# Where the relative bias of the max pass is added: VectorE with an fp32 copy, or TensorE with the fp16 parts

## The chip, the cores and the metric

The kernel runs on all eight cores of one Trainium2 chip. Two cores share a batch element of the input; each takes every second token as its queries. The metric is the device time of the slowest core in microseconds (us). Of a core's engines the text speaks of TensorE (PE in the profile; PEld is its weight load), VectorE (DVE), ScalarE (ACT), GpSimd (POOL) and SyncE (SP, which issues the DMAs).

## The reference

`x` is 4 x 2048 x 256; there are 16 heads of 16 dimensions and a bias table of 499 rows by 16 heads.

```
xn = layernorm(x)
q, k, v = split_heads(xn @ Wq + bq), ...             # 16 heads x 16
energy = q k^T
rel = clip(pos_q - pos_k + 2047, 0, 498)
energy += bias_table[rel]                            # per head
att = softmax(energy / (sqrt(256) * clip(temperature, 0.1, 10)))
attn_out = (att v) @ Wp + bp
ffn_out = gelu(xn @ binarize(w1)^T + b1) @ binarize(w2)^T + b2
out = x + attn_out + ffn_out
```

Since `rel` is clipped, the bias is the same number for all pairs but those of an early query with a late key. The kernel takes that number off the table, and adds what is left only in those tiles.

## The kernel before

A core holds 1024 queries of its own (two chunks of 512, `c` = 0 and 1) and 2048 keys. A *round* `h` is one head with one query chunk, so there are 32 rounds; head `n` is rounds 2n and 2n+1. Queries and keys are kept in stacks: 48 rows (high and low fp16 parts of 16 dimensions) at partition 0 for one half of the keys and at partition 64 for the other.

**Max pass.** For the softmax each query needs the largest score over all keys. A round has 16 *units*: key pair 0 or 1, query tile `s` = 0 to 3, half 0 or 1, in that order from slow to fast. In `max_unit` TensorE multiplies 128 queries with 512 keys (L506) into one of three PSUM banks (`MAX_BANKS`); in `reduce_unit` VectorE takes the maximum of each row (L925). A bank is used again when the unit three places before is done (`max_slot`). Units 8 to 11 of a round with `c` = 0 (key pair 1, `s` below 2) are the **near units**, four a head and 64 in all, named below s0H0, s0H1, s1H0 and s1H1. Only there the bias varies. VectorE adds it from `bias_max`, an fp32 copy that is read in reverse, writes the sum back to PSUM, and takes the maximum in the same instruction (L922, shown as CUSTOM_DVE with an instruction that reads the accumulator behind it).

**Score pass.** When a round's maxima are known they are split in two fp16 parts, turned by TensorE, and put as two more rows beside the queries, so that the score product (L527, keys by queries, 50 rows) yields scores less the maximum. Two key tiles, one of each half, make one exponential of 128 x 1024 on ScalarE (L724). Where the bias varies (`near` in `scores`, key tiles 6 and 7 of a round with `c` = 0), two products of the diagonal matrix `flip16` with `bias_exp`, the fp16 high and low parts of the bias, are added to the score in PSUM (L534). `times_v` (L550) multiplies four tiles of exponentials with V, four at a time in columns of the array.

**The order.** No engine plans its work at run time: `schedule()` writes one list, `STEPS`, sorted by due times, and each engine goes through it. Two units are one step, a round is 8 steps, and a round's exponentials lie 5.5 steps behind its last unit. So the near units of head n fall on the same steps as the near score tiles of head n - 1. Between them stand, in some rounds, the feed-forward's hidden products (`hidden`, L589 and L590; ScalarE's gelu at L760 empties the same banks as the exponentials), its output products (`ffn_out`, L600 and L601, which wait for GpSimd's split at L1153), and in round 0 the value products (`values`, L484).

**The bias.** GpSimd scales the table into `bias32` (L1083) and splits it into `bias16` (L1089 to L1091). SyncE stores both to DRAM and loads each head's part back, one row shifted by one element per partition: `load_bias` into `bias_max` (640 KB a head), `load_bias16` into `bias_exp` (256 KB a head), both with two buffers. For head 0 this happens between the loads of the first stacks (`load_first`), for later heads at the step "bias" of `STEPS`, 9 steps before the head's first unit.

Of the kernel before, what the change touches and what calls it, by code (L numbers as in the profile page):

```python
# [10 lines left out]
ALU = mybir.AluOpType  # L11
# [8 lines left out]
P = 128  # L20
BATCH, TOKENS, EMB = 4, 2048, 256
HEADS = 16
# [22 lines left out]
SLOTS = 3  # L45
HIGH_AT = {"q": 0, "k": 1}

TAB = 768
NEAR = 384
VARIED = 256  # L50
WIDE = CHUNK + P
X_SCALE = 2.0 ** 11
TOP = 2.0 ** 12

# [121 lines left out]
def build(nc, x, wq, bq, wk, bk, wv, bv, wp, bp, tab, temperature, w1t, b1, w2t, b2, out):  # L176
    with ExitStack() as ctx:
        def sb(name, shape, dt=F32):
            return ctx.enter_context(nc.sbuf_tensor(name, shape, dt))

        def sem(name):
            return ctx.enter_context(nc.semaphore(name))

        bias32_dram = nc.dram_tensor("bias32_dram", [HEADS, 2, TAB], F32).ap()
        bias16_dram = nc.dram_tensor("bias16_dram", [HEADS, 4, NEAR], F16).ap()


        ident = sb("ident", [P, P])
        ident16 = sb("ident16", [P, P], F16)
        flip16 = sb("flip16", [P, P], F16)  # L190
        fold16 = sb("fold16", [P, VCOLS], F16)
        all_ones = sb("all_ones", [P, P])
        scale = sb("scale", [P, 1])
# [50 lines left out]

        q_stack = sb("q_stack", [P, SLOTS, OWN], F16)
        k_stack = sb("k_stack", [P, SLOTS, OWN], F16)
        bias_max = sb("bias_max", [P, 2, 2, WIDE])
        bias_exp = sb("bias_exp", [P, 2, 4, 2 * P], F16)
        exps = sb("exps", [P, RING, CHUNK])
        att = early[:, 0:CHUNK]  # L250
# [18 lines left out]

        room = exps[:].rearrange("p r c -> p (r c)")  # L270
        tab_in = room[0:HEADS, 0:2 * VARIED].rearrange("h (o w) -> h o w", o=2)
        bias32 = room[0:HEADS, 2 * VARIED:2 * VARIED + 2 * TAB].rearrange("h (o w) -> h o w", o=2)
        bias16 = room[0:HEADS, 4 * TAB:4 * TAB + 2 * NEAR].bitcast(F16).rearrange("h (o a w) -> h o a w", o=2, a=2)

        ps = ctx.enter_context(nc.psum_tensor("ps", [P, 8, CHUNK], F32))

# [7 lines left out]
        bound_ready, bound_spread = sem("bound_ready"), sem("bound_spread")  # L284
        inverse_ok, factors_ok, v_factor_ok = sem("inverse_ok"), sem("factors_ok"), sem("v_factor_ok")
        w_high_ok, w_split = sem("w_high_ok"), sem("w_split")
        bias_made, bias_stored, bias16_stored = sem("bias_made"), sem("bias_stored"), sem("bias16_stored")

        var_ok, std_ok, rstd_ok, xn_ok = sem("var_ok"), sem("std_ok"), sem("rstd_ok"), sem("xn_ok")
        x_turned, xt_high_ok, xt_low_ok = sem("x_turned"), sem("xt_high_ok"), sem("xt_low_ok")  # L290
# [2 lines left out]

        first_loaded = [sem(f"first_loaded{f}") for f in range(3)]
        stack_loaded = [sem(f"stack_loaded{s}") for s in range(SLOTS)]
        bias_loaded = [sem(f"bias_loaded{s}") for s in range(2)]
        bias16_loaded = [sem(f"bias16_loaded{s}") for s in range(2)]
        unit_ready, unit_done = sem("unit_ready"), sem("unit_done")
        peak_ok, peak_split = sem("peak_ok"), sem("peak_split")
# [22 lines left out]
        def head_round(h):  # L322
            return h // QCHUNKS, h % QCHUNKS

        @block.sync
        def _(sp):
# [9 lines left out]
            def load_first(i):  # L336

                what, c = EARLY[i]
                sp.wait_ge(part_ok, i + 1)
                tokens = slice(c * CHUNK, (c + 1) * CHUNK)  # L340
                for half in range(2) if what == "q" else (c // QCHUNKS,):
                    cols = slice((c % QCHUNKS) * CHUNK, (c % QCHUNKS + 1) * CHUNK)
                    dst, part = (q_stack[:, 0, cols], q_part) if what == "q" else (k_stack[:, 0, cols], k_part)
                    load_rows(dst, HALF * half, part[0:HDIM, 0, :, tokens], HIGH_AT[what], first_loaded[FIRST_OF[i]])
# [21 lines left out]
            def load_stack(n):  # L366

                at_least(sp, part_ok, len(EARLY) if n < HEADS // KT else len(EARLY) + len(LATE))
                if n >= SLOTS:
                    sp.wait_ge(ring_taken, EXP_DONE[TILES * QCHUNKS * (n - SLOTS + 1) - 1])  # L370
                slot, j, ch = n % SLOTS, n // (HEADS // KT), HDIM * (n % (HEADS // KT))
                for half in range(2):
                    for part, dst, tokens in ((q_part, q_stack[:, slot, :], slice(0, OWN)),
                                              (k_part, k_stack[:, slot, :], slice(half * OWN, (half + 1) * OWN))):
                        load_rows(dst, HALF * half, part[ch:ch + HDIM, j, :, tokens],
                                  HIGH_AT["q" if part is q_part else "k"], stack_loaded[slot])

            def load_bias(n):

                if n >= 2:  # L380
                    sp.wait_ge(unit_done, MAX_DONE[QCHUNKS * UNITS * (n - 2) + 2 * TPC + 3])
                near = bias32_dram[n]
                sp.dma_start(bias_max[:, n % 2], bass.AP(tensor=near.tensor, offset=near.offset,
                                                         ap=[[1, P], [TAB, 2], [1, WIDE]])).then_inc(bias_loaded[n % 2], 16)

            def load_bias16(n):

                if n >= 2:
# [16 lines left out]
            sp.wait_ge(consts_ok, CONSTS)  # L405
            load_first(0)
            load_first(1)
            sp.wait_ge(bias_made, 1)
            sp.dma_start(bias32_dram, bias32).then_inc(bias_stored, 16)
            load_first(2)  # L410
            sp.wait_ge(bias_stored, 16)
            load_bias(0)
            for i in range(3, len(EARLY)):
                load_first(i)
            sp.wait_ge(bias_made, 2)
            sp.dma_start(bias16_dram.rearrange("h (o a) w -> h o a w", o=2), bias16).then_inc(bias16_stored, 16)
            load_stack(1)
            sp.wait_ge(bias16_stored, 16)
            load_bias16(0)

            sp.dma_start(bp_row, row_on_all(bp)).then_inc(rows_loaded, 16)
            for kind, args in STEPS:
                if kind == "stack":
                    load_stack(*args)
                elif kind == "bias":
                    load_bias(*args)
                    load_bias16(*args)
                elif kind == "turn":
                    load_peak(args[1])
# [9 lines left out]
        def _(pe):  # L439
# [48 lines left out]
            def max_slot(place):  # L488

                at_least(pe, unit_done, place - 2)  # L490
                return MAX_BANKS[place % 3]

            def max_unit(place, u):

                h, pair, s, half = unit_of(u)
                n, c = head_round(h)
                if n == 0:

                    needs = {(0, 0): 0, (0, 1): 1, (1, 0): 2}.get((c, pair))
                    if needs is not None and s == half == 0:  # L500
                        pe.wait_ge(first_loaded[needs], 16 * FIRST_LOADS[needs])
                elif u % (QCHUNKS * UNITS) == 0:
                    pe.wait_ge(stack_loaded[n % SLOTS], 16 * STACK_LOADS * ((n - 1) // SLOTS + 1))
                queries = slice((TPC * c + s) * P, (TPC * c + s + 1) * P)
                rows = slice(HALF * half, HALF * half + SROWS)
                pe.matmul(ps[:, max_slot(place), :], q_stack[rows, n % SLOTS, queries],  # L506
                          k_stack[rows, n % SLOTS, pair * CHUNK:(pair + 1) * CHUNK],
                          start=True, stop=True).then_inc(unit_ready, 1)

            def ring_slot(place):  # L510

# [290 lines left out]
        def _(dve):  # L802
# [106 lines left out]

            def reduce_unit(place, u):  # L910
                h, pair, s, half = unit_of(u)
                n, c = head_round(h)
                dve.wait_ge(unit_ready, place + 1)
                src = ps[:, MAX_BANKS[place % 3], :]
                into = peaks[:, h % 2, s, 2 * pair + half:2 * pair + half + 1]
                if c == 0 and s < 2 and pair == 1:

                    dve.wait_ge(bias_loaded[n % 2], 16 * (n // 2 + 1))
                    top = P * s + CHUNK - 1
                    stop = top - CHUNK  # L920
                    near = bias_max[:, n % 2, half, top:(stop if stop >= 0 else None):-1]
                    dve.tensor_tensor_reduce(out=src, in0=src, in1=near, scale=1.0, scalar=-3.0e38,  # L922
                                             op0=ALU.add, op1=ALU.max, accum_out=into).then_inc(unit_done, 1)
                else:
                    dve.tensor_reduce(into, src, AX.X, ALU.max).then_inc(unit_done, 1)  # L925

            def take_peak(h):
                dve.wait_ge(unit_done, MAX_DONE[UNITS * (h + 1) - 1])
# [108 lines left out]
        def _(pool):  # L1037
# [12 lines left out]

            pool.memset(all_ones[:, :], 1.0)
            pool.memset(zero_col[:, :], 0.0)
            for m in (ident, ident16, flip16):
                pool.memset(m[:, :], 0.0)
            pool.memset(bias32[:, :, VARIED:TAB], 0.0)
            pool.memset(bias16[:, :, :, VARIED:NEAR], 0.0)
            link(pool.memset(fold16[:, :], 0.0))
            for m in (ident, ident16):
                pool.affine_select(out=m[:, :], in_=m[:, :], compare_op=ALU.not_equal, fill=1.0, base=0,
                                   pattern=[[-1, P]], channel_multiplier=1).then_inc(ident_ok, 1)  # L1060
            pool.affine_select(out=flip16[:, :], in_=flip16[:, :], compare_op=ALU.not_equal, fill=ONE, base=1 - P,
                               pattern=[[1, P]], channel_multiplier=1).then_inc(ident_ok, 1)
            for g in range(P // VCOLS):
                ins = pool.affine_select(out=fold16[:, :], in_=fold16[:, :], compare_op=ALU.not_equal, fill=1.0,
                                         base=-VCOLS * g, pattern=[[-1, VCOLS]], channel_multiplier=1)
                link(ins)
# [8 lines left out]
                pool.memset(v_ones[:, :, :, HDIM:VCOLS], 1.0).then_inc(v_ones_ok, 1)  # L1075
                pool.wait_ge(v_ones_ok, 1)

            near, rest = bias32[:, :, 0:VARIED], tab_in

            def scale_bias():  # L1080

# [116 lines left out]
                    add_bv(args[1])  # L1198


IDENTS, CONSTS = 3, 2


# [36 lines left out]
```

## Time and profile before

| | |
|---|---|
| time, median of 3 runs | 474.3 us (473.88 to 476.5) |
| profiled execution, span of its slowest core (core 4) | 472.9 us; the page gives no other time of it |
| spans of the eight cores | 468.9 to 472.9 us |
| TensorE busy | 434.2 us, 92% |
| VectorE busy | 380.7 us, 80% |
| ScalarE busy | 352.6 us, 75% |
| GpSimd busy | 202.0 us, 43% |
| granted clock of TensorE, mean of core 4 | 0.993 |

TensorE's products are pipelined and their ends are modelled, so its busy time overlaps itself; what a product costs is read from the start of the next one. The chain that ended last is followed back from the last instruction to what released it, so each of its pieces is time that nothing else hid. An idle time in a row belongs to the engine that waited, and the name behind the arrow is what ended it.

### The profile page before, as it was taken

The numbers are of one execution on the slowest core, as the hardware profiler recorded it, in microseconds if no ns is written. First come the engines' busy times: TensorE is split into PE (matmuls) and PEld (weight loads), VectorE is DVE, ScalarE is ACT, GpSimd is POOL, SyncE is SP. The second block draws the span as 40 slices with busy tenths as digits, with TensorE's granted clock in tenths as the row PEclk, the third lists the DMA queues.
The fourth block names the chain that finished last, engine by engine and source line by source line (L and its number), as shares of the span: only waits on it lengthen the run. The fifth ranks groups of instructions, "written<-read, shape, count | busy, mean of one in ns | idle before, by whom it ended". The sixth has DMA issues, their size and how long they took to land.

```text
span 472.9 us, 8367 instructions; the slowest of 8 cores (468.9 to 472.9 us)
## 1 busy us (share of the span) xinstructions
PE 434.2 (92%) x2924; PEld 138.6 (29%) x2924; DVE 380.7 (80%) x818; ACT 352.6 (75%) x377; POOL 202.0 (43%) x288
## 2 busy tenths in 40 slices
PE   0387998999999999999999999999999999999996
PEld 0233642222223222253223222222222222223534
DVE  1976868999996987958996978999999999999123
ACT  3466667878788889846788889878878787878480
POOL 8148166222222594846222684852222222223252
PEclk9998998999999999999999999999999999999999
DMA  6913423231314122140313131232231413100002
GB/s 174 271 36 86 73 44 71 78 79 34 90 23 91 24 68 45 35 78 2 91 31 83 23 89 25 36 78 44 70 72 41 90 26 90 23 2 1 2 1 89
DMA packets 26777, 28.51 MB, mean 60 GB/s; under 512 B 5376, under 2 KB 19456, under 8 KB 26736
## 3 DMA queue, kind: packets, MB, share of 16 engines
q1 hardware_dynamic: 26736, 27.99, 26.7%
q8 instruction: 23, 0.38, 0.3%
q14 instruction: 18, 0.15, 0.1%
HBM read 20.36 MB, written 1.20 MB: 46 GB/s over the span
## 4 chain that ended last, share of the span: by engine, by line
PE 53%; DVE 38%; issue 4%; ACT 3%; DMA 2%; SPq 1%; ACTq 0%
DVE peaks L925 32%; PE ps L550 14%; PE ps L506 13%; PE ps L527 6%; PE ps L462 4%; PE ps L534 3%; PE ps L484 3%; PE ps L600 2%; DMA bqk_col<-in_bk 2%; PE ps L620 2%; PE ps L589 2%; PE ps L601 1%; PE ps L590 1%; ACT exps L724 1%; PE ps L560 1%
## 5 line engine op out<-in xcount | busy, mean ns | idle before, releaser
L724 ACT ACTIVATE exps<-ps,exp_scale 128x1024 f32<-128x1024 f32 x256 | 272.4, 1112 | 69.8 <-PE ps L527 47.9
L925 DVE TENSOR_REDUCE peaks<-ps 128x1 f32<-128x512 f32 x448 | 281.9, 680 | 23.1 <-PE ps L506 21.9
L506 PE MATMUL ps<-k_stack,q_stack 48*128 48x512 f16 x512 | 164.9, 386 | 6.6 <-DVE peaks L925 3.2
L527 PE MATMUL ps<-q_stack,k_stack 50*128 50x512 f16 x512 | 147.7, 382 | 2.0 <-ACT q_part L695 0.7
L550 PE MATMUL ps<-exps,v_ones 128*32 128x512 f32 x1024 | 136.4, 605 | 0.0
L1143 POOL TENSOR_SCALAR peak_rest<-peak 128x4 f32<-128x4 f32 x32 | 7.1, 222 | 205.0 <-DVE peak L930 205.0
L506 PEld LDWEIGHTS ps<-k_stack,q_stack 48*128 48x128 f16 x512 | 41.3, 93 | 170.9 <-DVE peaks L925 137.6
L922 DVE CUSTOM_DVE_ANT_0 ps<-ps,bias_max 128x512 f32<-128x512 f32 x64 | 43.5, 702 | 19.5 <-PE ps L506 19.5
L1117 POOL TENSOR_TENSOR early<-early 128x512 f16<-128x512 f32 x32 | 37.1, 1159 | 2.5
L1048 POOL TENSOR_TENSOR early<-early,zero_col 128x512 f16<-128x512 f32 x32 | 33.3, 1039 | 11.4 <-DVE x_in L949 7.7
L527 PEld LDWEIGHTS ps<-q_stack,k_stack 50*128 50x128 f16 x512 | 30.5, 94 | 17.3 <-ACT exps L724 6.3
L550 PEld LDWEIGHTS ps<-exps,v_ones 128*32 128x32 f32 x1024 | 20.1, 108 | 29.8 <-issue 29.8
L731 ACT ACTIVATE early<-ps 128x512 f32<-128x512 f32 x32 | 19.2, 600 | 3.5 <-PE ps L550 3.5
L534 PE MATMUL ps<-bias_exp,flip 128*128 128x128 f16 (+1 forms) x128 | 21.7, 251 | 0.0
L446 PE MATMUL ps<-ident,early 128*128 128x128 f32 x32 | 6.0, 351 | 14.8 <-ACT early L677 14.8
L1153 POOL TENSOR_TENSOR hid_parts<-early,hid_parts 128x512 f16<-128x512 f32 x16 | 18.5, 1155 | 1.3
L1098 POOL TENSOR_TENSOR k_part<-qk_val,k_part 128x512 f16<-128x512 f32 x8 | 9.7, 1217 | 19.2 <-DVE k_part L841 17.4
L1048 POOL TENSOR_TENSOR hid_parts<-early,zero_col 128x512 f16<-128x512 f32 x16 | 16.6, 1039 | 1.3
L1151 POOL TENSOR_TENSOR early<-early,hid_inverse 128x512 f32<-128x512 f32 x16 | 16.6, 1039 | 0.0
L560 PEld LDWEIGHTS ps<-fold,early 128*128 128x128 f16 x256 | 8.5, 96 | 26.1 <-DVE peaks L925 24.3
L600 PE MATMUL ps<-sign,hid_parts 128*128 128x256 bf16 x64 | 14.5, 273 | 0.7 <-issue 0.6
L601 PE MATMUL ps<-sign,hid_parts 128*128 128x256 bf16 x64 | 14.4, 273 | 0.0
(136 smaller groups left out, 389.1 us busy)
## 6 DMA issues: line engine op xcount, KB each, us to landing
bias_max<-bias_dram SPq DMA_DIRECT2D x16, 640.0 KB, 4.7
bias_exp<-bias_dram SPq DMA_DIRECT2D x16, 256.0 KB, 4.2
x_in<-in_x SPq DMA_DIRECT2D x4, 512.0 KB, 9.7
q_stack<-q_part SPq DMA_DIRECT2D x30, 64.0 KB, 2.3
k_stack<-k_part SPq DMA_DIRECT2D x30, 64.0 KB, 2.3
k_stack<-k_part SPq DMA_DIRECT2D x34, 32.0 KB, 2.0
q_stack<-q_part SPq DMA_DIRECT2D x34, 32.0 KB, 2.0
hid_parts<-in_w1t SPq DMA_DIRECT2D x1, 1024.0 KB, 7.0
```

The lines of the kernel that those rows point to most:

```text
L506: pe.matmul(ps[:, max_slot(place), :], q_stack[rows, n % SLOTS, queries], k_stack[rows, n % SLOTS, pair * CHUNK:(pair + 1) * CHUNK], start ...
L527: last = pe.matmul(ps[:, bank + b, :], k_stack[rows, n % SLOTS, i * P:(i + 1) * P], q_stack[rows, n % SLOTS, c * CHUNK:(c + 1) * CHUNK], s ...
L534: last = pe.matmul(ps[:, bank + b, 0:width], flip16[:, :], bias_exp[:, n % 2, 2 * half + part, 2 * P - width:2 * P], start=False, stop=par ...
L550: last = pe.matmul(ps[g * VCOLS:(g + 1) * VCOLS, ATT_BANK, :], v_ones[:, key_tile, n, :], exps[:, tile % RING, :], start=quad == 0, stop=q ...
L600: pe.matmul(dst, hid_high[:, m, cols], sign2[:, m, :], start=m == 0, stop=False)
L601: last = pe.matmul(dst, hid_low[:, m, cols], sign2[:, m, :], start=False, stop=m == HT - 1)
L724: act.activation(exps[:, at:at + len(tiles), :], ps[:, bank:bank + len(tiles), :], ACT.Exp, scale=exp_scale[:, 0:1]).then_inc(ring_taken, 1)
L731: act.activation(att, ps[:, ATT_BANK, :], ACT.Copy).then_inc(att_copied, 1)
L922: dve.tensor_tensor_reduce(out=src, in0=src, in1=near, scale=1.0, scalar=-3.0e38, op0=ALU.add, op1=ALU.max, accum_out=into).then_inc(unit_ ...
L925: dve.tensor_reduce(into, src, AX.X, ALU.max).then_inc(unit_done, 1)
L1048: return pool.tensor_tensor(to, what, zero_col[:, 0:1].to_broadcast([P, what.shape[1]]), ALU.add)
L1117: pool.tensor_tensor(att_parts[:, 1, :], att, att_parts[:, 0, :], ALU.subtract).then_inc(att_split, 1)
```

## The change

The fp32 copy of the bias in DRAM and in SBUF, its memset, its store and its 16 loads are gone. In `max_unit` a near unit is followed by two products of a new diagonal matrix `one16` with the high and the low part in `bias_exp`, read in reverse and added in PSUM; TensorE waits for the load of `bias_exp` there, and tells VectorE after the second of them. VectorE takes all maxima with the plain instruction. On the SP queue the order of the early loads changes, and GpSimd builds `one16` beside the other diagonals (`IDENTS` is 4).

```
-            def load_bias(n):
-
-                if n >= 2:
-                    sp.wait_ge(unit_done, MAX_DONE[QCHUNKS * UNITS * (n - 2) + 2 * TPC + 3])
-                near = bias32_dram[n]
-                sp.dma_start(bias_max[:, n % 2], bass.AP(tensor=near.tensor, offset=near.offset,
-                                                         ap=[[1, P], [TAB, 2], [1, WIDE]])).then_inc(bias_loaded[n % 2], 16)
...
             load_first(1)
-            sp.wait_ge(bias_made, 1)
-            sp.dma_start(bias32_dram, bias32).then_inc(bias_stored, 16)
             load_first(2)
-            sp.wait_ge(bias_stored, 16)
-            load_bias(0)
-            for i in range(3, len(EARLY)):
-                load_first(i)
             sp.wait_ge(bias_made, 2)
             sp.dma_start(bias16_dram.rearrange("h (o a) w -> h o a w", o=2), bias16).then_inc(bias16_stored, 16)
-            load_stack(1)
+            load_first(3)
             sp.wait_ge(bias16_stored, 16)
             load_bias16(0)
+            for i in range(4, len(EARLY)):
+                load_first(i)
+            load_stack(1)
...
-                    load_bias(*args)
                     load_bias16(*args)
...
-                pe.matmul(ps[:, max_slot(place), :], q_stack[rows, n % SLOTS, queries],
-                          k_stack[rows, n % SLOTS, pair * CHUNK:(pair + 1) * CHUNK],
-                          start=True, stop=True).then_inc(unit_ready, 1)
+                bank = max_slot(place)
+                near = c == 0 and s < 2 and pair == 1
+                last = pe.matmul(ps[:, bank, :], q_stack[rows, n % SLOTS, queries],
+                                 k_stack[rows, n % SLOTS, pair * CHUNK:(pair + 1) * CHUNK],
+                                 start=True, stop=not near)
+                if near:
+
+                    pe.wait_ge(bias16_loaded[n % 2], 16 * (n // 2 + 1))
+                    top, width = P * s, (2 - s) * P
+                    for part in range(2):
+                        what = bias_exp[:, n % 2, 2 * half + part, 2 * P - 1:(top - 1 if top else None):-1]
+                        last = pe.matmul(ps[:, bank, CHUNK - width:CHUNK], one16[:, :], what,
+                                         start=False, stop=part == 1)
+                last.then_inc(unit_ready, 1)
...
-                if c == 0 and s < 2 and pair == 1:
-
-                    dve.wait_ge(bias_loaded[n % 2], 16 * (n // 2 + 1))
-                    top = P * s + CHUNK - 1
-                    stop = top - CHUNK
-                    near = bias_max[:, n % 2, half, top:(stop if stop >= 0 else None):-1]
-                    dve.tensor_tensor_reduce(out=src, in0=src, in1=near, scale=1.0, scalar=-3.0e38,
-                                             op0=ALU.add, op1=ALU.max, accum_out=into).then_inc(unit_done, 1)
-                else:
-                    dve.tensor_reduce(into, src, AX.X, ALU.max).then_inc(unit_done, 1)
+                dve.tensor_reduce(into, src, AX.X, ALU.max).then_inc(unit_done, 1)
...
-            pool.memset(bias32[:, :, VARIED:TAB], 0.0)
             pool.memset(bias16[:, :, :, VARIED:NEAR], 0.0)
...
+            pool.affine_select(out=one16[:, :], in_=one16[:, :], compare_op=ALU.not_equal, fill=ONE, base=0,
+                               pattern=[[-1, P]], channel_multiplier=1).then_inc(ident_ok, 1)
```

## Rows read from the trace of the kernel before

**Rows 1.** The page's chain that ended last: shares by engine, then by line.
```profile
PE 53%; DVE 38%; issue 4%; ACT 3%; DMA 2%; SPq 1%; ACTq 0%
DVE peaks L925 32%; PE ps L550 14%; PE ps L506 13%; PE ps L527 6%; PE ps L462 4%; PE ps L534 3%; PE ps L484 3%; PE ps L600 2%; DMA bqk_col<-in_bk 2%; PE ps L620 2%; PE ps L589 2%; PE ps L601 1%; PE ps L590 1%; ACT exps L724 1%; PE ps L560 1%
```

**Rows 2.** That chain in order of time, 119 to 142 us (start, us, what).
```profile
119.19 0.37 PE ps L506
...
129.96 0.33 PE ps L506
...
141.71 0.37 PE ps L506
```

**Rows 3.** Busy time of each engine in one near stage.
```profile
125.75:130.32 4.57, 4.57 (x32) 1.31 (x30) 3.53 (x11) 2.70 (x3) 0.00 (x0) 1.00 0.51 144
```

**Rows 4.** VectorE's timeline, same stage (start, us, instruction; idle before it, releaser).
```profile
125.75 0.68 DVE L922 CUSTOM_DVE_ANT_0 ps<-ps,bias_max 128x512 f32<-128x512 f32 x1
...
127.50 0.70 DVE L922 CUSTOM_DVE_ANT_0 ps<-ps,bias_max 128x512 f32<-128x512 f32 x1 [0.32 <-PE ps L506]
...
130.32 1.89 DVE L925 TENSOR_REDUCE peaks<-ps 128x1 f32<-128x512 f32 x3 [0.62 <-PE ps L506]
```

**Rows 5.** TensorE's timeline, same stage (start, us, product; x2 is two merged).
```profile
126.00 0.39 PE L506 MATMUL ps<-k_stack,q_stack 48*128 48x512 f16 x1
126.00 0.39 PE L527 MATMUL ps<-q_stack,k_stack 50*128 50x512 f16 x1
126.32 0.28 PE L534 MATMUL ps<-bias_exp,flip 128*128 128x128 f16 x2
126.54 0.39 PE L527 MATMUL ps<-q_stack,k_stack 50*128 50x512 f16 x1
...
127.08 0.39 PE L506 MATMUL ps<-k_stack,q_stack 48*128 48x512 f16 x2
127.30 0.38 PE L527 MATMUL ps<-q_stack,k_stack 50*128 50x512 f16 x1
127.61 0.39 PE L534 MATMUL ps<-bias_exp,flip 128*128 128x256 f16 x2
127.94 0.39 PE L527 MATMUL ps<-q_stack,k_stack 50*128 50x512 f16 x1
```

**Rows 6.** Near stage of head 8: chain, TensorE's timeline, its weight loads.
```profile
254.25 0.22 PE ps L590
...
258.50 0.39 PE L506 MATMUL ps<-k_stack,q_stack 48*128 48x512 f16 x2
...
259.03 0.09 PEld L527 LDWEIGHTS ps<-q_stack,k_stack 50*128 50x128 f16 x1 [0.44 <-ACT early L760]
```

**Rows 7.** Near stage of head 6: timelines of GpSimd and TensorE.
```profile
202.13 1.15 POOL L1153 TENSOR_TENSOR hid_parts<-early,hid_parts 128x512 f16<-128x512 f32 x1
...
203.38 0.27 PE L600 MATMUL ps<-sign,hid_parts 128*128 128x256 bf16 x1 [0.63 <-issue]
```

**Rows 8.** Head 0: GpSimd's timeline, DMAs 30 to 60 us (us to landing), chain.
```profile
40.37 1.15 POOL L1091 TENSOR_TENSOR exps<-exps 16x512 f16<-16x512 f32 x1
...
bias_dram<-exps SPq DMA_DIRECT2D x1, 48.0 KB, 2.7
bias_exp<-bias_dram SPq DMA_DIRECT2D x1, 256.0 KB, 5.3
...
50.45 0.32 PE ps L506 x2
```

**Rows 9.** VectorE's groups by line (count, then busy us, mean ns, idle before).
```profile
L925 DVE TENSOR_REDUCE peaks<-ps 128x1 f32<-128x512 f32 x448 | 281.9, 680 | 23.1 <-PE ps L506 21.9
L922 DVE CUSTOM_DVE_ANT_0 ps<-ps,bias_max 128x512 f32<-128x512 f32 x64 | 43.5, 702 | 19.5 <-PE ps L506 19.5
L922 DVE DVE_READ_ACCUMULATOR2_ANT peaks<- 128x1 f32 x64 | 8.9, 139 | 0.0
```

**Rows 10.** The chain at the end: fp32 products of 256 columns.
```profile
460.85 2.80 PE ps L620 x12
```

More of the change, by code:

```diff
@@ L46 @@
 HIGH_AT = {"q": 0, "k": 1}
-TAB = 768
 NEAR = 384
 VARIED = 256
-WIDE = CHUNK + P
 X_SCALE = 2.0 ** 11
@@ L182, in sem @@
             return ctx.enter_context(nc.semaphore(name))
-        bias32_dram = nc.dram_tensor("bias32_dram", [HEADS, 2, TAB], F32).ap()
         bias16_dram = nc.dram_tensor("bias16_dram", [HEADS, 4, NEAR], F16).ap()
@@ L190, in build @@
         flip16 = sb("flip16", [P, P], F16)
+        one16 = sb("one16", [P, P], F16)
         fold16 = sb("fold16", [P, VCOLS], F16)
@@ L246, in build @@
         k_stack = sb("k_stack", [P, SLOTS, OWN], F16)
-        bias_max = sb("bias_max", [P, 2, 2, WIDE])
         bias_exp = sb("bias_exp", [P, 2, 4, 2 * P], F16)
@@ L271, in build @@
         tab_in = room[0:HEADS, 0:2 * VARIED].rearrange("h (o w) -> h o w", o=2)
-        bias32 = room[0:HEADS, 2 * VARIED:2 * VARIED + 2 * TAB].rearrange("h (o w) -> h o w", o=2)
-        bias16 = room[0:HEADS, 4 * TAB:4 * TAB + 2 * NEAR].bitcast(F16).rearrange("h (o a w) -> h o a w", o=2, a=2)
+        near32 = room[0:HEADS, 2 * VARIED:4 * VARIED].rearrange("h (o w) -> h o w", o=2)
+        bias16 = room[0:HEADS, 4 * VARIED:4 * VARIED + 2 * NEAR].bitcast(F16).rearrange("h (o a w) -> h o a w", o=2, a=2)
         ps = ctx.enter_context(nc.psum_tensor("ps", [P, 8, CHUNK], F32))
@@ L286, in build @@
         w_high_ok, w_split = sem("w_high_ok"), sem("w_split")
-        bias_made, bias_stored, bias16_stored = sem("bias_made"), sem("bias_stored"), sem("bias16_stored")
+        bias_made, bias16_stored = sem("bias_made"), sem("bias16_stored")
         var_ok, std_ok, rstd_ok, xn_ok = sem("var_ok"), sem("std_ok"), sem("rstd_ok"), sem("xn_ok")
@@ L295, in build @@
         stack_loaded = [sem(f"stack_loaded{s}") for s in range(SLOTS)]
-        bias_loaded = [sem(f"bias_loaded{s}") for s in range(2)]
         bias16_loaded = [sem(f"bias16_loaded{s}") for s in range(2)]
@@ L911, in reduce_unit @@
                 h, pair, s, half = unit_of(u)
-                n, c = head_round(h)
                 dve.wait_ge(unit_ready, place + 1)
@@ L1052, in _ @@
             pool.memset(zero_col[:, :], 0.0)
-            for m in (ident, ident16, flip16):
+            for m in (ident, ident16, flip16, one16):
                 pool.memset(m[:, :], 0.0)
-            pool.memset(bias32[:, :, VARIED:TAB], 0.0)
             pool.memset(bias16[:, :, :, VARIED:NEAR], 0.0)
@@ L1076, in ones_beside_v @@
                 pool.wait_ge(v_ones_ok, 1)
-            near, rest = bias32[:, :, 0:VARIED], tab_in
+            near, rest = near32, tab_in
             def scale_bias():
@@ L1198, in _ @@
                     add_bv(args[1])
-IDENTS, CONSTS = 3, 2
+IDENTS, CONSTS = 4, 2
 def kernel(L0_attn_x, L0_attn_Wq, L0_attn_bq, L0_attn_Wk, L0_attn_bk, L0_attn_Wv, L0_attn_bv, L0_attn_Wp, L0_attn_bp,
```

## Prediction

> **What bounds the kernel now.** I read the chain that ended last first, by engine and by line: TensorE holds 53% of it and VectorE 38%; VectorE's plain maximum (L925) holds 32%, and its add-and-max (L922), which the change replaces, is not among the lines [rows 1]. Then the same chain in order of time over one head. A head takes 22.5 us in two halves: from 119.19 to 130.3 the chain runs through TensorE, and from there to 141.7 through VectorE's maxima [rows 2]. The reader is to see that the chain changes sides twice a head, so that "the bound" is a matter of the stage.
>
> The four near units of a head lie at the end of the TensorE half. By the order in `STEPS` they stand among the score tiles that take the same bias for the head before: unit s0H0 (query tile 0, half 0), P times V, s0H1, two near score tiles, s1H0, s1H1, two near score tiles, s2H0. I cut that stretch out: VectorE is busy 3.53 of 4.57 us, TensorE all of it [rows 3]. VectorE's own timeline agrees: the add-and-max of s0H0 starts without idle time, that of s1H0 waits 0.32 us for TensorE, and the maximum at the stage's end 0.62 us [rows 4]. So VectorE leaves the stage waiting. The change adds to TensorE here, and takes from VectorE here.
>
> **What a near unit will cost TensorE.** The new pair of products has a twin in the trace: a near score tile is a 50-row product and then two 128-row products of a diagonal matrix with the same fp16 bias parts (L527, L534). By the starts in [rows 5] the product takes 0.32 us (126.00 to 126.32), a pair of 128 columns 0.22 (126.32 to 126.54) and a pair of 256 columns 0.33 (127.61 to 127.94). I take 0.32, 0.22 and 0.32. The pair for query tile 0 has 256 columns, for query tile 1 128.
>
> The pair costs more than itself. Today products of the two halves, which use different rows of the array, run together: s0H1 starts with the first score product at 126.00, and s1H0 and s1H1 are one entry of 0.39 us [rows 5]. A 128-row pair behind each unit ends this.
> - s0H0: the pair, 0.32 us ahead of P times V.
> - s0H1: it and the score product beside it now take 0.32 us; after, 0.32 + 0.32 + 0.32 = 0.96. Plus 0.64.
> - s1H0 and s1H1: the two and the next score product now take 127.08 to 127.61, 0.53 us; after, 0.32 + 0.22 + 0.32 + 0.22 + 0.32 = 1.40. Plus 0.87.
>
> That is 1.83 us a head: 1.08 for the pairs, 0.75 for the lost overlap. TensorE has nothing to hide it behind.
>
> Does each head pay it? Heads 1, 2, 3, 7 and 10 to 15 (ten) show the pattern of [rows 2]: 18.3 us. In heads 4, 5, 8 and 9 the feed-forward's hidden products stand behind s0H0's P times V: there s1H0 and s1H1 start at 258.50 as one entry, and the next score product, at 259.03, waited for ScalarE's gelu (the 0.44 us before its weight load) [rows 6]. After: 258.50 + 0.32 + 0.64 = 259.46, and 1.08 later, at 260.54, that product, 1.51 late: 6.0 us. In head 6 an output product of the feed-forward, behind s1H0, waits 0.63 us for GpSimd's split, which ends at 203.28 [rows 7]. Of 0.32 + 0.64 + 0.22 the wait takes 0.63; s1H1 adds 0.22 and a lost overlap of 0.32: 1.1 us. In head 0 value products stand between the pairs of units, on a chain that is TensorE's (50.45 [rows 8]): 0.32 + 0.64 and 0.32 + 0.44 make 1.7. Sum: 18.3 + 6.0 + 1.1 + 1.7 = 27.1 us.
>
> **What does not pay it back.** VectorE's 64 add-and-max of 702 ns, each with 139 ns to read the accumulator, become maxima of 680 ns [rows 9]: 64 x 22 ns = 1.4 us if the reading overlaps, 64 x 161 ns = 10 us if not. All of it lies where VectorE leaves the stage waiting, so I take 0; it pays only if VectorE were last there. A loss by it is excluded, since the instruction that takes its place is the shorter one. The 16 fp32 loads and the store of the table go; no wait for them is on the chain, so nothing else becomes late in their place: 0. GpSimd drops one memset and writes one more diagonal while the first loads are under way: 0.
>
> **The new wait.** TensorE now waits for the fp16 bias inside the max pass; value products and scores stand behind it in its queue, and VectorE and ScalarE wait for those. For head 0 GpSimd writes the parts until 41.52; the store takes 2.7 us and the load 5.3 us from issue to landing [rows 8]: 49.5, and up to 1.2 later with the issues, against first use at 50.8 (50.45 + 0.32). Covered, barely: 0, with 1 us as the other end. On the SP queue the key and query loads of the last two early chunks now stand behind that store and load, and no longer behind the fp32 ones; they leave about 2 us later than today and land before the units of the second key pair need them: 0. For later heads the load keeps its place in `STEPS`, 13 steps (of 16 a head, so some 18 us) ahead of the near units.
>
> **The unknown.** The new pair reads the bias with step -1. No row shows such a read by TensorE. The lower end is the forward price. For the upper end I take the slowest stream of the trace: an fp32 product of 256 columns is two entries of 2.80 / 12 = 0.23 us [rows 10], where 256 fp16 columns take 0.11 (half of the 0.22 between starts of 512 columns, [rows 6]). A pair of 256 would then cost 0.72 us more, one of 128 0.36 more, a head 2.16, all heads 35 us. I take the forward price, since type and width are those of the twin. It is not below it: the columns are the same.
>
> The Trainium skill, "SBUF — State Buffer", Door 1, in the passage on cachelines, says that accesses within one line of 16 bytes run at full bandwidth; eight fp16 values in reverse order stay in such a line, so by it the step costs nothing and the sum stays. No run here shows it yet.
>
> **The sum.** The profiled execution spans 472.9 us, the only time that the page gives of it; with 27.1 it is 500.0. The median of the runs, 474.3, is 1.4 above that span; I carry this over: 501.
>
> **Rivals.**
> - *The weight loads hide.* A 128-row product with a load of its own starts 0.22 us before the next in the hidden layer [rows 6]. If the diagonal's load hid as well, a product would cost 0.22 and the pairs 0.21 and 0.11: s0H0 0.21; s0H1 0.22 + 0.21 + 0.32 - 0.32 = 0.43; the two of s1 0.22 + 0.11 + 0.22 + 0.11 + 0.32 - 0.53 = 0.45; 1.09 a head, about 17 us, 491. Against it: the twin pairs take 0.11 more than their streams in just this place. The Trainium skill, "TensorE: Matmul & The Clock Gate", Part 2, says that the queue pulls weight loads ahead of running products when they go to the background buffer; by that rule 491 would come. The trace speaks against it here: a pair of 128 columns takes 0.22 us [rows 5].
> - *The reversed read is slow*: 536 at the upper end, 511 if the streams take double (0.64 a head, 10 us).
> - *VectorE is last in the near stage after all* (the other side): TensorE's ends are modelled, and it may have more than 1.8 us of room there. Then the shorter maxima decide, and 1.4 to 10 us come off: 464 to 473. The point is whether VectorE comes out of the stage with work waiting. For it: s0H0 is taken without idle time. Against it: the 0.32 and 0.62 us that follow, and no L922 on the chain.
> - *The new wait decides*: each microsecond that head 0's bias comes after 50.8 is one on the time; 2 us late makes 503.
>
> **Chances.** Forecast, the late first bias included (496 to 506), 76%; hidden loads, or other room on TensorE (482 to 496), 12%; slow read 6%; other side 4%; no visible change 2%. The range that leaves out about 2 in 10 is 488 to 508. Faster by over 0.5% (about what a measurement of this kernel can tell from no change) 4%, within it 2%, slower 94%.
>
> **What would show it.** In the profile after: 128 new entries on TensorE, with 0.32 and 0.22 us from a pair to the next start; no entry with both units of s1; heads of some 24.3 us, with the VectorE half still 11.3; VectorE waiting about 1 us in front of each near unit. I am wrong if the pairs take 0.21 and 0.11 (hidden loads) or beyond 0.5 us (slow read), if TensorE stands still for over 1 us near 50.8, or if the heads last as long as before.

## The result, and the profile after

The changed kernel takes 501.23 us (median of 4 runs, 500.53 to 501.8) against 474.41 us for the kernel before in the same comparison: 1.056 of its time, 95% interval 1.0535 to 1.0582. The prediction was 501. The profiled execution's slowest core spans 499.1 us, 26.2 more than before, where the sum was 27.1; the median lies 2.1 us above the span instead of 1.4, so two misses of just under 1 us cancel in the median: that it came out at 501 to the microsecond is in part luck. Ratios leave out runs in which the cores of a die ran at a lower clock; the medians of the times do not.

The page's chain of the changed kernel, by engine and by line (answers to [rows 1]; L910 is now VectorE's only maximum, L492 the max pass's product, L501 the new pair, L522 the score product, L529 the score tiles' pair, L545 P times V):

```profile
PE 56%; DVE 36%; issue 3%; ACT 2%; DMA 2%; SPq 1%; ACTq 0%
DVE peaks L910 30%; PE ps L492 14%; PE ps L545 13%; PE ps L522 7%; PE ps L529 3%; PE ps L501 3%; PE ps L446 3%; PE ps L468 3%; DMA bqk_col<-in_bk 2%; PE ps L595 2%; PE ps L615 2%; PE ps L584 1%; PE ps L596 1%; PE ps L585 1%; ACT exps L719 1%
```

TensorE's share has grown, and the new line holds 3% of the chain by itself. The same chain in order of time over one head (answers to [rows 2] and [rows 5]; columns: start, us, what):

```profile
99.37 0.37 PE ps L492
...
104.87 0.38 PE ps L492
105.25 0.32 PE ps L501 x2
105.58 0.99 PE ps L545 x8
106.57 0.32 PE ps L492
106.89 0.32 PE ps L501 x2
107.21 0.32 PE ps L522
107.53 0.22 PE ps L529 x2
107.75 0.32 PE ps L522
108.07 0.22 PE ps L529 x2
108.29 0.32 PE ps L492
108.61 0.22 PE ps L501 x2
108.82 0.32 PE ps L492
109.14 0.22 PE ps L501 x2
109.36 0.32 PE ps L522
...
111.96 0.33 PE ps L492
...
112.32 0.47 DVE peaks L910
...
123.71 0.37 PE ps L492
```

Read it against the sum: each near unit's product is followed by its own pair, 0.32 us for 256 columns and 0.22 for 128, and no near unit shares an entry with a score product or with the other half any more. The TensorE half lasts from 99.37 to 112.3, 12.9 us, where it was 11.1; the VectorE half from there to 123.7, 11.4 us as before. The head takes 24.34 us instead of 22.52.

VectorE's timeline in that stage, and its group of maxima (answers to [rows 4] and [rows 9]):

```profile
104.14 2.46 DVE L910 TENSOR_REDUCE peaks<-ps 128x1 f32<-128x512 f32 x4
107.25 0.69 DVE L910 TENSOR_REDUCE peaks<-ps 128x1 f32<-128x512 f32 x1 [0.65 <-PE ps L501]
108.86 1.29 DVE L910 TENSOR_REDUCE peaks<-ps 128x1 f32<-128x512 f32 x2 [0.92 <-PE ps L501]
111.00 0.69 DVE L910 TENSOR_REDUCE peaks<-ps 128x1 f32<-128x512 f32 x1 [0.85 <-PE ps L492]
112.32 1.29 DVE L910 TENSOR_REDUCE peaks<-ps 128x1 f32<-128x512 f32 x2 [0.62 <-PE ps L492]
```
```profile
L910 DVE TENSOR_REDUCE peaks<-ps 128x1 f32<-128x512 f32 x512 | 323.2, 680 | 71.8 <-PE ps L501 39.7 <-PE ps L492 31.6
```

VectorE's own work did get shorter, 377.8 us busy instead of 380.7. The time went into waiting: 71.8 us of idle time in front of its maxima, where the two kinds had 23.1 and 19.5 before, and 39.7 of it ended by the new pair.

### The profile page after: what moved, and what is told of

Same layout as the page of the kernel before. It is cut to its first block, busy times and chain, and to the rows that moved or that the text cites. A ratio compares the mean times of both kernels' runs of the same rounds, so it can differ in the third digit from the quotient of the medians.

```text
span 499.1 us, 8480 instructions; the slowest of 8 cores (496.2 to 499.1 us)
## 1 busy us (share of the span) xinstructions
PE 459.6 (92%) x3052; PEld 149.2 (30%) x3052; DVE 377.8 (76%) x754; ACT 353.3 (71%) x377; POOL 201.2 (40%) x289
## 4 chain that ended last, share of the span: by engine, by line
PE 56%; DVE 36%; issue 3%; ACT 2%; DMA 2%; SPq 1%; ACTq 0%
DVE peaks L910 30%; PE ps L492 14%; PE ps L545 13%; PE ps L522 7%; PE ps L529 3%; PE ps L501 3%; PE ps L446 3%; PE ps L468 3%; DMA bqk_col<-in_bk 2%; PE ps L595 2%; PE ps L615 2%; PE ps L584 1%; PE ps L596 1%; PE ps L585 1%; ACT exps L719 1%
## 5 line engine op out<-in xcount | busy, mean ns | idle before, releaser
L910 DVE TENSOR_REDUCE peaks<-ps 128x1 f32<-128x512 f32 x512 | 323.2, 680 | 71.8 <-PE ps L501 39.7
L492 PE MATMUL ps<-k_stack,q_stack 48*128 48x512 f16 x512 | 170.9, 386 | 7.2 <-DVE peaks L910 3.2
L522 PE MATMUL ps<-q_stack,k_stack 50*128 50x512 f16 x512 | 147.9, 382 | 1.4 <-ACT q_part L690 0.7
L545 PE MATMUL ps<-exps,v_ones 128*32 128x512 f32 x1024 | 136.4, 605 | 0.0
L492 PEld LDWEIGHTS ps<-k_stack,q_stack 48*128 48x128 f16 x512 | 42.6, 93 | 173.9 <-DVE peaks L910 139.4
L522 PEld LDWEIGHTS ps<-q_stack,k_stack 50*128 50x128 f16 x512 | 30.7, 94 | 18.7 <-issue 8.2
L545 PEld LDWEIGHTS ps<-exps,v_ones 128*32 128x32 f32 x1024 | 20.1, 108 | 29.4 <-issue 26.2
L529 PE MATMUL ps<-bias_exp,flip 128*128 128x128 f16 (+1 forms) x128 | 21.7, 251 | 0.0
L501 PE MATMUL ps<-bias_exp,one 128*128 128x256 f16 (+1 forms) x128 | 21.7, 251 | 0.0
L595 PE MATMUL ps<-sign,hid_parts 128*128 128x256 bf16 x64 | 14.5, 273 | 0.1
L755 ACT ACTIVATE early<-ps,b_col,gelu_scale 128x512 f32<-128x512 f32 x16 | 11.6, 773 | 4.1 <-PE ps L585 4.1
## 6 DMA issues: line engine op xcount, KB each, us to landing
hid_parts<-in_w2t SPq DMA_DIRECT2D x1, 1024.0 KB, 11.1
```

Of the source, the lines that this page charges most:

```text
L492: last = pe.matmul(ps[:, bank, :], q_stack[rows, n % SLOTS, queries], k_stack[rows, n % SLOTS, pair * CHUNK:(pair + 1) * CHUNK], start=Tru ...
L501: last = pe.matmul(ps[:, bank, CHUNK - width:CHUNK], one16[:, :], what, start=False, stop=part == 1)
L522: last = pe.matmul(ps[:, bank + b, :], k_stack[rows, n % SLOTS, i * P:(i + 1) * P], q_stack[rows, n % SLOTS, c * CHUNK:(c + 1) * CHUNK], s ...
L529: last = pe.matmul(ps[:, bank + b, 0:width], flip16[:, :], bias_exp[:, n % 2, 2 * half + part, 2 * P - width:2 * P], start=False, stop=par ...
L545: last = pe.matmul(ps[g * VCOLS:(g + 1) * VCOLS, ATT_BANK, :], v_ones[:, key_tile, n, :], exps[:, tile % RING, :], start=quad == 0, stop=q ...
L595: pe.matmul(dst, hid_high[:, m, cols], sign2[:, m, :], start=m == 0, stop=False)
```

## Experiments

The theory: all of the loss is TensorE's time in the near stage, two thirds of it the pairs and one third the overlap that they break; the reversed read, VectorE's shorter maxima, the missing DMAs and the new wait are worth nothing. The rivals are those of the prediction. Ratios are to the kernel before, in the same comparison.

### The read forward

```
-                        what = bias_exp[:, n % 2, 2 * half + part, 2 * P - 1:(top - 1 if top else None):-1]
+                        what = bias_exp[:, n % 2, 2 * half + part, top:2 * P]
```

> The changed kernel, but the new pairs read the bias forward (step 1) instead of in reverse; in the max pass the bias is thus added in the wrong order, all else is the same. Theory (the reversed read costs nothing, the 27 us are the pairs and the lost overlap): 501 us, within 0.5% of the changed kernel. Rival (part of the 27 us is the reversed read): faster than the changed kernel by what the read costs, 496 or below.

Measured: 501.31 us, ratio 1.0548 (1.0519 to 1.0577), against 501.23 and 1.0558. The reversed read costs nothing that this comparison can tell (its interval is about 1.4 us to either side); that rival is out.

### TensorE's half and VectorE's half alone

Without the pairs:

```
-                if near:
-
-                    pe.wait_ge(bias16_loaded[n % 2], 16 * (n // 2 + 1))
...
+                                 start=True, stop=True)
```

> The changed kernel without the new pairs and without TensorE's new wait; the max pass leaves the bias out. What is left of the change: plain maxima on VectorE, no fp32 copy and its loads, the new order of early loads. Theory (VectorE's shorter maxima and the missing DMAs lie off the chain): 474 us, 473 to 475, heads of 22.5 us. Rival (they are worth something that TensorE's pairs outweighed): 464 to 472.

Measured: 475.34 us, ratio 1.0007 (0.9987 to 1.0027). All that the change takes away together, 64 add-and-max, 16 loads of 640 KB and the early store, is worth nothing that shows (the interval is about 1 us to either side). VectorE's timeline shows why: with plain maxima (L902) it ends the near stage with the same 0.62 us of waiting as in [rows 4].

```profile
105.72 1.29 DVE L902 TENSOR_REDUCE peaks<-ps 128x1 f32<-128x512 f32 x2 [0.39 <-PE ps L492]
107.22 0.69 DVE L902 TENSOR_REDUCE peaks<-ps 128x1 f32<-128x512 f32 x1 [0.22 <-PE ps L492]
108.54 1.89 DVE L902 TENSOR_REDUCE peaks<-ps 128x1 f32<-128x512 f32 x3 [0.62 <-PE ps L492]
```

The other half, on the kernel before:

```
+                bank = max_slot(place)
...
+                if near:
+
+                    top, width = P * s, (2 - s) * P
+                    for part in range(2):
+                        what = xt_high[:, 2, 0, 2 * P - 1:(top - 1 if top else None):-1]
+                        last = pe.matmul(ps[:, bank, CHUNK - width:CHUNK], zero16[:, :], what,
+                                         start=False, stop=part == 1)
```

> The kernel before, with VectorE's add-and-max and all its DMAs as they were, and behind each near unit's product two products of a zero matrix with 256 or 128 columns of another fp16 tile, read in reverse: TensorE's half of the change alone, with no new wait. Theory (TensorE's half is the whole of it): 501, 500 to 503. Rival (VectorE's saving was worth 1.4 to 10 us in the changed kernel): 503 to 511. Rival (the new wait or the new order of the loads costs something): below 500.

Measured: 501.86 us, ratio 1.0563 (1.0529 to 1.0597). The pairs alone, with VectorE's long instruction, the fp32 copy and the old order of the loads still there, reproduce the whole loss. The two runs together leave nothing that shows for the other parts of the change.

### What of it is the pairs, and what the overlap

Where the units of both halves follow each other, both products first and then both pairs:

```
+                    held.append((place, u))
...
+                if held and not (kind == "max" and args[1] % 2 and args[1] == held[-1][1] + 1):
+                    add_bias()
```

> The changed kernel, with one edit in the near units: where the units of both halves follow each other on TensorE, both products first, then both pairs. Theory: from the first product of s1 to the score product behind it 0.96 us instead of 1.40, in 14 heads, and 0.87 in head 0; 7 us less: 494 (492 to 496). Rival (the overlap of the two halves is worth nothing, the pairs alone cost the time): 501.

Measured: 493.82 us, ratio 1.0416 (1.0392 to 1.044), against a forecast of 494. The chain of its near stage shows where the 7 us come from (L508 the product, L489 the pair, L533 the score product):

```profile
106.05 0.32 PE ps L508 x2
106.37 0.33 PE ps L489 x4
106.70 0.32 PE ps L533
```

From the first product of s1 to the score product 0.65 us, plus 0.32 for that product: 0.97 instead of 1.40. Both products run in 0.32 us again, which gives back 0.32 us, and four short products behind one change of matrix cost as much as one pair of 256 columns, 0.33 us instead of two times 0.22, which gives back 0.11. The head takes 23.91 us, 0.43 less.

One product instead of two behind each unit (`for part in range(1)`):

> The changed kernel with one product behind each near unit (the high part of the bias) instead of two; the max pass leaves the low part out. Theory: 0.11 us less for each of the two wide and 0.05 for each of the two narrow ones, 0.32 a head, 5 us in all: 496 (494 to 498); the change of matrix and the lost overlap stay. Rival (the pairs' columns are the whole cost): half of the 27 us goes, 488. A clock below full in the near stages, as with pairs of one column, would show as a time above 498.

Measured: 498.05 us, ratio 1.0471 (1.0436 to 1.0506), just above the range's upper edge. The head is 24.01 us, 0.33 less than with pairs, as forecast; the single products hold 0.22 and 0.16 us of the chain where the pairs held 0.32 and 0.22. That makes 5 us over all heads, and the time fell by 3. What differs is the clock: seven of the cores spend one or more stretches of some 3.5 to 7 us at about half of the full clock, core 3 three of them (from about 74.5, 84.5 and 347.5 us), core 1 none.

```profile
core 1: 491.3 us, clock 0.997
...
core 3: 495.6 us, clock 0.985
```

Core 1 has the 5 us: it spans 491.3 us, where the five cores of the changed kernel with that clock (0.997) span 496.2 to 499.1. The rival at 488 is out.

Pairs of one column each:

```
-                        what = bias_exp[:, n % 2, 2 * half + part, 2 * P - 1:(top - 1 if top else None):-1]
-                        last = pe.matmul(ps[:, bank, CHUNK - width:CHUNK], one16[:, :], what,
+                        what = bias_exp[:, n % 2, 2 * half + part, 2 * P - 1:2 * P]
+                        last = pe.matmul(ps[:, bank, CHUNK - 1:CHUNK], one16[:, :], what,
```

> The changed kernel with pairs of one column each, so that the weight loads and the lost overlap stay and the streams go; the bias is added to one column only. Theory: a pair takes some 0.18 us (0.11 beyond its streams, and two short products) instead of 0.32 and 0.22, 0.36 us a head less, 6 us in all: 493 to 497. Rival (the time is in the streamed columns): 474 plus a few us, below 485.

Measured: 512.81 us, ratio 1.0753 (1.0707 to 1.0799): less work, and slower than the changed kernel. Neither theory said that. Its cores differ widely:

```profile
core 1: 491.0 us, clock 0.990
...
core 4: 508.2 us, clock 0.950
```

On core 4 the busy times of three stretches around a near stage tell it (columns: stretch, us, then busy us of PE, PEld, DVE, ACT and POOL, granted clock, DMA share, GB/s):

```profile
100.00:104.80 4.80, 4.78 (x38) 1.33 (x35) 4.73 (x12) 4.04 (x5) 3.09 (x6) 1.00 0.35 70
104.80:109.00 4.20, 4.20 (x29) 1.49 (x28) 3.09 (x6) 2.31 (x3) 0.00 (x0) 0.99 0.02 5
109.00:116.00 7.00, 7.00 (x29) 1.27 (x28) 3.63 (x7) 3.23 (x3) 0.51 (x3) 0.52 0.19 37
```

The granted clock is full until about 109, while the last two near score tiles are still running, and then 0.52, which is about the lower of its two levels (1.2 GHz). So the time of this run doesn't answer the question; the pairs themselves do. At the full clock the chain on core 1 gives each pair 0.13 to 0.14 us, and core 1's head lasts 23.79 us (111.27 to 135.06, the starts of VectorE's half), 0.55 less than with full pairs, where 0.36 was forecast. So the columns are 0.55 of 1.82 us a head, and the change of matrix with the lost overlap is the rest. That holds for what the pairs show; as a time of the whole kernel it wasn't measured undisturbed.

### Is it the place?

The query tiles of the second key pair in reverse order:

```
+    if h and h % QCHUNKS == 0 and pair == 1:
+        s = TPC - 1 - s
```

> The changed kernel with the query tiles of the second key pair taken in reverse order in heads 1 to 15, so that the near units stand behind the near score tiles, at the start of the half in which the chain runs through VectorE. Theory (TensorE has no more than 0.3 us of room in that half, busy 10.96 of 11.25): some 1.3 to 1.9 us a head are still paid, 494 to 502. Rival (only the place beside the near score tiles made the pairs dear): 474 to 485.

Measured: 494.61 us, ratio 1.0396 (1.0357 to 1.0435), the cheapest end of the theory's range. A head takes 23.69 us (98.59 to 122.28 in the chain; L495 the product, L504 the pair, L548 P times V):

```profile
98.59 0.37 PE ps L495
...
108.04 0.32 PE ps L495
108.36 0.22 PE ps L504 x2
108.58 0.99 PE ps L548 x8
...
113.46 0.02 issue
...
122.28 0.37 PE ps L495
```

The chain stays with TensorE up to 113.46, 14.9 us instead of 11.1, and VectorE's half shrinks to 8.8: the near units turned a part of VectorE's half into TensorE's. Of the 1.82 us a head 1.17 are still paid, about the pairs' own 1.08. Leaving the place beside the near score tiles saves 0.65, a little less than the lost overlap of 0.75, and the pairs find almost no free time on TensorE in either half.

### A version that beats both

The near score tiles lose an overlap of the same kind in both kernels: product, pair, product, pair. With both products first, on the kernel before:

```
                 for b, tile in enumerate(tiles):
...
+                    if near:
+                        nears.append((b, half))
+                for b, half in nears:
...
                     for part in range(2):
                         last = pe.matmul(ps[:, bank + b, 0:width], flip16[:, :],
```

> The kernel before, with one edit in the near score tiles: both score products of the two halves first, then both pairs of bias products, so that the products overlap and one matrix serves four products in a row. Theory (lost overlap and the 0.11 us at each change cost the time in the near stage): the first score step of a near stage goes from 1.08 to 0.86 us, the second from 1.50 to 1.07; 0.65 us a head in ten heads, 0.43 in the four with hidden products, 0.2 in head 6, 0.9 at the end: 9 us less, 465 (462 to 469). Rival (VectorE ends the stage as soon as TensorE gets shorter, and nothing is gained): 472 to 474.

Measured: 466.84 us, ratio 0.9837 (0.9818 to 0.9856): 8 us below the kernel before. Its near stage in the chain (L528 the score product, L537 the pairs):

```profile
103.36 0.32 PE ps L506
103.68 0.22 PE ps L528 x2
103.90 0.33 PE ps L537 x4
104.23 0.32 PE ps L506 x2
104.55 0.22 PE ps L528 x2
104.77 0.54 PE ps L537 x4
105.31 0.32 PE ps L506
```

The two score steps take 0.87 and 1.08 us where [rows 5] had 1.08 and 1.50. The head goes from 22.5 to 21.9 us.

Both regroupings on the changed kernel:

> The edits of both other runs on the changed kernel. Theory: 494 less 0.87 us a head in the near score tiles (about 12 us in all): 482 (478 to 485), still slower than the kernel before. Rival (VectorE takes over the stage): 488 or more.

Measured: 480.18 us, ratio 1.0124 (1.0101 to 1.0146). Grouping the units gave 7 us, grouping the score tiles 14 more, and still the bias on TensorE loses against the bias on VectorE. The score tiles give more here than the 8 us on the kernel before: a head goes from 23.91 to 23.07 us, 0.84 less, and there from 22.52 to 21.88, 0.64 less, since there the first score product already ran beside s0H1 ([rows 5]).

Last, the regrouped score tiles with plain maxima and no pairs:

> The near score tiles with both products first, as in the run of 466.8 us, and plain maxima on VectorE with the bias left out of the max pass. It asks whether VectorE's shorter maxima are worth something once TensorE's stage is shorter. Theory (VectorE still waits 0.45 us for TensorE at the stage's end in the run of 466.8): 467, 466 to 468. Rival (they now show): 464 or less.

Measured: 466.23 us, ratio 0.9803 (0.9777 to 0.983), against 466.84 and 0.9837: the intervals overlap, and a plain head lasts 21.88 us in both. Even with TensorE's near stage 0.6 us shorter VectorE's saving isn't worth more than this comparison can tell.

## Why the prediction was right, and where it missed

- **The stage.** "VectorE leaves the stage waiting" was the step on which the sign rested. The run without pairs (1.0007) and the run with pairs alone (1.0563) confirm it from both sides.
- **Prices from the twin.** 0.32 and 0.22 us for the pairs came out to the hundredth. The rival of hidden loads is out. A pair of 128 columns holds the chain for 0.22 us, and four such products in a row (the run with units first) for 0.33, so what is not stream, 0.11 us, is paid once per change from half of the array's rows to all, not once per load. The Trainium skill, "TensorE: Matmul & The Clock Gate", Part 2, has weight loads pulled ahead of running products into the background buffer. The trace agrees for the later of the four loads, and not for the first; whether the 0.11 us are that load or the change of rows itself, no run tells apart.
- **The lost overlap.** 0.75 us a head was argued from two entries that ran together. Regrouping s1H0 and s1H1 gave back 0.43 a head where 0.44 was forecast; 0.32 of that is overlap, and 0.11 one change of rows less. The part at s0H1 had no run of its own.
- **The reversed read.** At the forward price, shown by the forward run: the new products take a mean of 251 ns, and so do the forward-reading ones of the score tiles. The Trainium skill, "SBUF — State Buffer", Door 1, in its passage on cachelines, has accesses to the same 16-byte line run at full bandwidth, and a step of -1 stays in such a line for eight fp16 values. The trace agrees.
- **Heads.** Between the ends of near stages nine of the ten plain heads grew by 1.82 us (forecast 1.83; head 1 stands below) and those with hidden products by 1.50 (1.51).
- **Missed: head 6.** It grew by 0.93 us, not 1.1: 25.15 to 26.08.
- **Missed: head 0.** The forecast was 1.72. From the first near unit to the product behind the fourth the chain took 3.48 us before, from 50.45 ([rows 8]) to 53.93, and takes 4.97 now:

```profile
51.22 0.32 PE ps L492
...
52.50 1.31 PE ps L468 x12
...
56.19 0.32 PE ps L492 x2
```

That is 1.5, and the starts on TensorE give 3.48 and 4.98 on each of the eight cores. The missing 0.2 is two times 0.11, which the sum left out: the value products (L468) behind a pair take 1.31 us instead of 1.42, since pair and values use all rows and the change of rows is already paid. With 18.2 for the plain heads, 6.0 and 0.9 the sum would be 26.6. The two profiled cores differ by 26.2 with another mix. The core of the kernel before ran part of head 1 at about half of the full clock (0.52, from 73.5 us), so its head 1 lasted 30.1 us, where cores at the full clock took 28.7, and grew by only 0.4 to 30.5; against that the changed kernel's core began its first unit 0.8 us later.

```profile
73.50:77.00 3.50, 2.88 (x10) 0.87 (x10) 2.24 (x8) 1.67 (x3) 3.04 (x5) 0.52 0.31 54
```

- **Missed: the new wait, too pessimistic.** "Covered, barely" was priced with the store and load of [rows 8], 2.7 and 5.3 us. In the changed kernel the store lands after 1.7 us, and the load 3.5 us after its issue at 44.06: at 47.6, for a first pair at 51.47. How much of that comes from the missing fp32 loads is not shown; in the forward run, which lacks them too, the load took 4.7.

```profile
44.06 0.48 SPq L379 DMA_DIRECT2D bias_exp<-bias_dram  x1
...
bias_exp<-bias_dram SPq DMA_DIRECT2D x1, 256.0 KB, 3.5
bias_dram<-exps SPq DMA_DIRECT2D x1, 48.0 KB, 1.7
```

- **Missed: VectorE's waits.** I wrote about 1 us in front of each near unit. The pair ended an idle time of VectorE in front of 32 of the 64 (39.7 us in all); in the stage above in front of s0H1 and s1H0, 0.65 and 0.92, while s0H0 and s1H1 were taken without one. In the four heads with hidden products the wait in front of s0H1 is 4.21 us, and was 3.5 before.

## What to carry to other kernels

Work moved to another engine is priced in the stage where it lands: here VectorE's shorter instruction was worth nothing and TensorE's pair its full price, because the chain ran through TensorE exactly there. A product over all rows of the array costs more than its columns when it separates products that ran side by side in half of the rows each; look for such products, and issue the side-by-side ones first and the wide ones together behind them (8 us here, by splitting one loop in two). Look for a twin of the new instruction elsewhere in the same trace: here it gave the price to the hundredth of a microsecond.

## What the runs showed of the hardware

Taking columns out of the pairs made the kernel slower. With one column per pair the granted clock of TensorE fell to about half, mostly in the last 2.5 us of near stages, six times or more on six of the eight cores (mean clocks 0.943 to 0.965), and three times and once on the other two (0.983 and 0.990), and the spans of the cores went from 491.0 to 508.2 us with it, although TensorE's modelled busy share stayed at 92% of the span. With half the columns it fell up to three times a core (0.985 to 0.997). With all of them it fell once behind the start-up, on one core near 73.5 us (0.992 to 0.997), as it did near there on four cores of the kernel before. Why short pairs bring the clock down, no run shows. So an ablation that thins TensorE's work can move its clock, and its time is then no measure of what was taken out: read the price from entries at the full clock.
